# Pooled-token sums by one strided reduction for a channel block: an attention and displaced-convolution kernel on eight cores

## Chip, cores and metric

One Trainium2 chip, all 8 cores in one launch. The time is device microseconds (us) of the slowest core, from first to last instruction with what lies around it; lower is better. The verdicts on a change go by 2%.

## What is computed

The input x is 2 x 384 x 96 x 96. Layer 0 adds to x an attention block on the group-normalised x. Half of its heads attend inside 2x2 windows ("high"), the other half attend from every pixel to the 2x2-pooled tokens ("low"):

```python
def _lofi(x, Wl_q, Wl_kv, Wl_proj, bl_proj):
    q = (x.reshape(Bx, N, C) @ Wl_q)...
    xp = x.reshape(Bx, Hx // WS, WS, Wx // WS, WS, C).mean(axis=(2, 4))
    kv = (xp.reshape(Bx, M, C) @ Wl_kv)...
    attn = softmax(einsum('bhnd,bhmd->bhnm', q, k) * SCALE)
    ...
```

Layer 1 adds a displaced 5x5 depthwise convolution of the normalised result. The change touches only how the sum of the four pixels of each 2x2 window (the numerator of the mean above) is made.

## The kernel before, in words

Four cores work on each batch element: two have the role LOW (cores 0, 2, 4, 6) and two the role HIGH (1, 3, 5, 7). All run one program and branch on the role. `group_scales_and_tables` (to about 65 us) makes the statistics and weights. Then the HIGH cores run `window_attention`, and the LOW cores run `low_projections`, which writes q, k and v to DRAM. After it comes a block boundary; the LOW cores then run `global_attention` over what was written, from about 225 us to the last stages. Every core ends with `output_projection` and `displaced_convolution`.

`low_projections` (the only function that the change edits) takes the image in 6 chunks of 1536 pixels (TOK). A chunk has CT = 3 blocks of 128 channels and, for each, 384 windows (WIN) of WN = 4 pixels. The pixels are stored window-major: `normalise_piece` (L264) writes the normalised block `xn[:, ct, :]` (the trace calls it lxn) so that the four pixels of window w lie at w, w+384, w+768 and w+1152. For each chunk s:

- DVE (VectorE) normalises the next chunk's block (two instructions, L264); ACT (ScalarE) casts it to fp16 (`xh`, L691, "high part"); POOL (GpSimd) subtracts for the low part (`xl`, L715).
- DVE sums the windows of the chunk (`window_sums`, L748) into `pool4` (the trace calls it pool); ACT casts all three blocks in one instruction (`ph`, L698); DVE makes the low part (`pl`, L753).
- PE (TensorE) runs ten units in a ring of 8 banks: six q units of nine matmuls over 512 pixels, two k units, two v units (L648, L641). It begins a chunk when all xh and xl of the chunk are there, and the k units when ph and pl are there.
- ACT moves each unit out of the bank (L677, L679, L681, L683) and DVE makes the rest of q and k (L762, L765). SP saves to DRAM.

The order on each engine is written by hand. DVE: the three sums of chunk s; the rest of q0; pl; the rest of q1; normalise block 0 of chunk s+1, rest of q2; normalise block 1, rest of q3; rest of q4; normalise block 2, rest of q5; rests of k. ACT: ph of chunk s, then the moves, with the high parts of the next chunk's blocks 0, 1, 2 after the moves of q2, q3 and q5 (`AHEAD_AT = (2, 3, 5)`). POOL: only the low parts, in order. So the moves of a chunk stand on ACT behind the cast that waits for the chunk's sums.

The semaphore `summed` counts the finished instructions of the sums. Three places wait on it: ACT's cast of ph, DVE's normalise of the next chunk (which overwrites the xn that the sums read), and the chain of additions inside `window_sums`.

Of the kernel before, what the change touches and what calls it, by code (L numbers as in the profile page):

```python
# [21 lines left out]
def group_scales_and_tables(nc, x, role, to_groups, from_groups, mean_rstd, role_sb, offset, difference, taps_dram, weight, wh, wl,  # L22
# [4 lines left out]
    f32 = mybir.dt.float32  # L27
    ALU, ACT, AX = mybir.AluOpType, mybir.ActivationFunctionType, mybir.AxisListType
    P, SIZE = offset.shape[0], difference.shape[0]
# [15 lines left out]
    with ExitStack() as ctx:  # L45
# [66 lines left out]
        def wide(ap):  # L112

            return ap.unsqueeze(2).broadcast_to([SIZE, P, SIZE])

        @block.gpsimd
        def _(pool):
# [3 lines left out]
            for axis in range(2):  # L121
                if axis:

                    pool.wait_ge(masked, axis)
                nc.gpsimd.tensor_tensor(dist[:, :, :], diff[:, :].unsqueeze(1).broadcast_to([SIZE, P, SIZE]),
                                        wide(whole[:, axis, :]), ALU.add).then_inc(dist_set, 1)
                pool.wait_ge(dist_set, axis + 1)
                if axis:

                    pool.wait_ge(taps_saved, 16)  # L130
                nc.gpsimd.tensor_tensor(bell[:, :, :], dist[:, :, :], wide(rest[:, axis, :]), ALU.add).then_inc(bell_set, 1)

                pool.wait_ge(bell_done, axis + 1)
                pool.wait_ge(masked, axis + 1)
                nc.gpsimd.tensor_tensor(bell[:, :, :], bell[:, :, :], near[:, :, :], ALU.mult).then_inc(tap_done, 1)

            pool.wait_ge(w_hi_set, 1)
            pool.wait_ge(w_scaled, 1)
            nc.gpsimd.tensor_tensor(wl[:, :, :], w_stage[:, :, :], wh[:, :, :], ALU.subtract).then_inc(w_set, 1)
            pool.wait_ge(w_set, 1)  # L140

        @block.vector
        def _(dve):
            count = [0]

            def link(ins):

                count[0] += 1
                ins.then_inc(step, 1)
                dve.wait_ge(step, count[0])  # L150

            def split_offsets():
# [3 lines left out]
                o = off[:, :, :].rearrange("m p a -> m a p")  # L156
                link(v.tensor_scalar(whole[:, :, :], o, MAGIC, None, ALU.add))
                link(v.tensor_scalar(whole[:, :, :], whole[:, :, :], MAGIC, None, ALU.subtract))
# [375 lines left out]
def low_projections(nc, roles, x, x_ring, wh, wl, mean_rstd, q_dram, k_dram, v_dram):  # L534

    f32, f16 = mybir.dt.float32, mybir.dt.float16
    ALU = mybir.AluOpType
    H, D, PIX = q_dram.shape[1], q_dram.shape[2], q_dram.shape[3]
    CHUNKS, LANES, WN, IMW = 6, 128, 4, 96
    TOK = PIX // CHUNKS  # L540
    CT = x.shape[0] // LANES
# [20 lines left out]
    with ExitStack() as ctx:  # L562
        def sb(name, shape, dt=f32):
            return ctx.enter_context(nc.sbuf_tensor(name, shape, dt))

        def sem(name):
            return ctx.enter_context(nc.semaphore(name))

        xn = sb("lxn", [LANES, CT, TOK])
        xh, xl = sb("lxh", [LANES, 2, CT, TOK], f16), sb("lxl", [LANES, 2, CT, TOK], f16)  # L570
        pool4 = sb("pool4", [LANES, CT, WIN])
# [5 lines left out]
        x_loaded, xn_done, xh_done, xl_done = [sem(f"lx_loaded{i}") for i in range(2)], sem("lxn_done"), sem("lxh_done"), sem("lxl_done")  # L577
        summed, ph_done, pl_done = sem("pool_summed"), sem("ph_done"), sem("pl_done")
# [85 lines left out]
        @block.scalar  # L664
        def _(act):
            def move(s, n):
                kind, mt, i = units[n]
                u = UNITS * s + n
                act.wait_ge(unit_done, u + 1)
                src = ring_ps[:, u % RING, :]  # L670
                if s > 0 and kind == "q":

                    act.wait_ge(q_saved, 16 * 2 * MT * s)
                elif s > 0:
                    act.wait_ge(kv_saved, 16 * KV_LOADS * s)
                if kind == "q":
                    ins = nc.scalar.mul(q_st[:, mt, 0, i * BANK:(i + 1) * BANK], src[0:M, :], 1 / W_UP)  # L677
                elif kind == "k":
                    ins = nc.scalar.mul(k_st[:, mt, 0, :], src[0:M, 0:WIN], MEAN)  # L679
                elif i == 0:  # L680
                    ins = nc.scalar.mul(v_st[:, 0:2, :], src[:, 0:2 * HD].rearrange("p (a n) -> p a n", a=2), MEAN)  # L681
                else:
                    ins = nc.scalar.mul(v_st[:, 2, :], src[:, 0:HD], MEAN)  # L683
                ins.then_inc(act_evac, 1)

            def high_part(s, ct):
                act.wait_ge(xn_done, CT * s + ct + 1)
                if s >= 2:

                    act.wait_ge(unit_done, UNITS * (s - 1))  # L690
                nc.scalar.copy(xh[:, s % 2, ct, :], xn[:, ct, :]).then_inc(xh_done, 1)  # L691

            def pooled_high(s):

                act.wait_ge(summed, CT * (WN - 1) * (s + 1))
                if s > 0:
                    act.wait_ge(unit_done, UNITS * s)
                nc.scalar.copy(ph[:, :, :], pool4[:, :, :]).then_inc(ph_done, 1)  # L698

            with act.If(roles["scalar"] == LOW):  # L700
                for ct in range(CT):
                    high_part(0, ct)
                for s in range(CHUNKS):
                    pooled_high(s)
                    for n in range(UNITS):
                        move(s, n)
                        if n in AHEAD_AT and s + 1 < CHUNKS:
                            high_part(s + 1, AHEAD_AT.index(n))
# [13 lines left out]
        @block.vector  # L722
        def _(dve):
            def normalise(s, ct):
                if s >= 1:

                    dve.wait_ge(x_loaded[s % 2], 16 * CT * ((s + 1) // 2))
                if s >= 1:

                    dve.wait_ge(xh_done, CT * (s - 1) + ct + 1)  # L730
                    dve.wait_ge(xl_done, CT * (s - 1) + ct + 1)
                    dve.wait_ge(summed, (WN - 1) * CT * s)
                normalise_piece(nc, xn[:, ct, :], x_ring[:, s % 2, ct, :], mean_rstd, ct, IMW).then_inc(xn_done, 1)

            def window_sums(s, ct):
                base = (WN - 1) * (CT * s + ct)
                view = xn[:, ct, :].rearrange("p (i w) -> p i w", i=WN)
                for i in range(1, WN):
                    if i == 1:

                        dve.wait_ge(xn_done, CT * s + ct + 1)
                        if s > 0:
                            dve.wait_ge(pl_done, s)
                    else:

                        dve.wait_ge(summed, base + i - 1)
                    first = view[:, 0] if i == 1 else pool4[:, ct, :]
                    nc.vector.tensor_tensor(pool4[:, ct, :], first, view[:, i], ALU.add).then_inc(summed, 1)  # L748

            def pooled_low(s):  # L750

                dve.wait_ge(ph_done, s + 1)
                nc.vector.tensor_tensor(pl[:, :, :], pool4[:, :, :], ph[:, :, :], ALU.subtract).then_inc(pl_done, 1)  # L753

            def rest(s, n):
                kind, mt, i = units[n]
                u = UNITS * s + n

                dve.wait_ge(act_evac, u + 1)
                if kind == "q":  # L760
                    at = slice(i * BANK, (i + 1) * BANK)
                    ins = nc.vector.scalar_tensor_tensor(q_st[:, mt, 1, at], ring_ps[0:M, u % RING, :], 1 / W_UP, q_st[:, mt, 0, at],  # L762
                                                         ALU.mult, ALU.subtract)
                else:
                    ins = nc.vector.scalar_tensor_tensor(k_st[:, mt, 1, :], ring_ps[0:M, u % RING, 0:WIN], MEAN, k_st[:, mt, 0, :],  # L765
                                                         ALU.mult, ALU.subtract)
                ins.then_inc(dve_evac, 1)

            with dve.If(roles["vector"] == LOW):
                for ct in range(CT):  # L770
                    normalise(0, ct)
                for s in range(CHUNKS):
                    for ct in range(CT):
                        window_sums(s, ct)
                    for n in LOW_UNITS:
                        if n in AHEAD_AT and s + 1 < CHUNKS:
                            normalise(s + 1, AHEAD_AT.index(n))
                        if n == POOLED_AT:
                            pooled_low(s)
                        rest(s, n)  # L780
# [888 lines left out]
```

## Time and profile before

| what | value |
|---|---|
| median of 3 runs | 1860.92 us |
| lowest and highest of them | 1813.28 and 1878.58 us |
| the profiled execution | 1817.95 us |
| its span (core 0, the slowest) | 1816.2 us |
| spans of the four LOW cores | 1804.5 to 1816.2 us |
| spans of the four HIGH cores | 577.2 to 580.0 us |
| busy share of the span, core 0: PE, DVE, ACT, POOL | 89%, 82%, 63%, 77% |

The profile shows the slowest core, a LOW one. The profiled execution's own time is 1.75 us above its span. A busy share is an average over stages with different limits; the edited stage lies between about 71 and 225 us.

### The profile page before, as it was taken

What the parts mean: (1) busy time and instruction counts of PE and PEld (TensorE: products, weight loads), DVE (VectorE), ACT (ScalarE), POOL (GpSimd) and SP (SyncE); (2) the same over time, 40 slices, a digit from 0 to 9 for tenths busy, and PEclk for the clock granted to TensorE, in tenths of its full rate; (3) what the DMA queues carried; (4) which work ended last, traced back from release to release, by engine and by line L of the source; (5) the groups of instructions that cost most, each with busy time, mean ns of one, the idle gap of its engine ahead of it and who ended that gap; (6) DMA issues with size and microseconds to landing.
All of it is one profiled execution on the core that took longest, in us unless ns stands there. A gap on an engine that the chain in (4) does not pass through costs nothing. (4 is left out here: it accounts for less than half of the span.)

```text
span 1816.2 us, 28501 instructions; the slowest of 8 cores (577.2 to 1816.2 us)
## 1 busy us (share of the span) xinstructions
PE 1613.6 (89%) x10762; PEld 632.8 (35%) x10762; DVE 1485.6 (82%) x2195; ACT 1151.7 (63%) x2196; POOL 1393.5 (77%) x678
## 2 busy tenths in 40 slices
PE   0187769999999999999999999999999999998468
PEld 0154413333333333333333333333333333332147
DVE  7788688888888898898998898998888998980184
ACT  1244305667777777777777777777777777767452
POOL 3244203789998999988999999999899999889530
PEclk9998857999999999999999999999999999999788
DMA  9645315889999999999999999999999999999586
GB/s 294 220 143 170 86 35 105 181 170 192 199 200 203 197 199 198 202 198 198 201 199 196 201 207 200 199 198 195 205 201 200 201 195 195 207 200 191 119 239 149
DMA packets 110315, 339.99 MB, mean 187 GB/s; under 512 B 48602, under 2 KB 55546, under 8 KB 108922
## 3 DMA queue, kind: packets, MB, share of 16 engines
q0 software_dynamic: 46224, 252.47, 71.3%
q1 hardware_dynamic: 63722, 84.74, 16.2%
q8 instruction: 87, 1.43, 0.3%
q10 hardware_dynamic: 224, 0.88, 0.1%
q14 instruction: 58, 0.48, 0.1%
HBM read 59.72 MB, written 25.88 MB: 47 GB/s over the span
## 5 line engine op out<-in xcount | busy, mean ns | idle before, releaser
L1213 DVE TENSOR_REDUCE part_max<-max_ps 128x1 f32<-128x512 f32 (+2 forms) x1620 | 1184.9, 790 | 151.2 <-PE max_ps L1021 149.4
L1096 ACT ACTIVATE probs<-score_ps 128x512 f32<-128x512 f32 x1944 | 1000.7, 607 | 377.1 <-PE score_ps L1034 370.4
L1153 POOL TENSOR_TENSOR prob_sum<-prob_sum,probs 128x1536 f32<-128x1536 f32 x249 | 1008.2, 4049 | 6.3 <-DMA probs<-probs 6.0
L1021 PE MATMUL max_ps<-k_ring,q_ring 96*128 96x512 f16 (+1 forms) x2160 | 650.6, 369 | 33.3 <-DVE part_max L1213 14.9
L1034 PE MATMUL score_ps<-q_ring,k_ring 98*128 98x512 f16 x1944 | 650.0, 385 | 11.8 <-ACT probs L1096 5.7
L1138 POOL DMA_DIRECT2D probs<-probs x321 | 424.3, 1337 | 125.1 <-PE out_ps L1045 111.3
L1045 PE MATMUL out_ps<-probs,v_ring 128*32 128x384 f32 x5184 | 489.8, 496 | 0.0
L1034 PEld LDWEIGHTS score_ps<-q_ring,k_ring 98*128 98x128 f16 x1944 | 187.6, 97 | 507.7 <-ACT probs L1096 328.7
L1021 PEld LDWEIGHTS max_ps<-k_ring,q_ring 96*128 96x128 f16 x2160 | 209.1, 99 | 224.9 <-DVE part_max L1213 37.9
L1045 PEld LDWEIGHTS out_ps<-probs,v_ring 128*32 128x32 f32 x5184 | 136.1, 109 | 218.2 <-issue 144.8
L1153 POOL TENSOR_TENSOR prob_sum<-probs 128x1536 f32<-128x1536 f32 x36 | 125.0, 3473 | 49.2 <-issue 49.1
L715 POOL TENSOR_TENSOR lxl<-lxn,lxh 128x1536 f16<-128x1536 f32 x18 | 58.0, 3236 | 81.1 <-ACT lxh L691 81.1
L648 PE MATMUL lring_ps<-lxh,wh 128*96 128x512 f16 x108 | 46.2, 428 | 41.8 <-issue 22.6
L1161 POOL TENSOR_TENSOR o_norm<-out_sb,recip 128x384 f32<-128x384 f32 x36 | 58.6, 1628 | 9.3 <-DVE recip L1198 9.3
L1187 DVE STREAM_TRANSPOSE sum_t<-sum_sb 128x384 f32<-128x384 f32 x36 | 20.5, 570 | 50.8 <-ACT sum_sb L1111 50.8
L1111 ACT ACTIVATE sum_sb<-score_ps 128x384 f32<-128x384 f32 x36 | 17.6, 490 | 66.9 <-PE score_ps L1057 66.9
L246 PE MATMUL g_ps<-mean_sq,to_g 128*32 128x2 f32 x6 | 0.5, 192 | 57.9 <-DVE mean_sq L201 57.9
L691 ACT CAST lxh<-lxn 128x1536 f16<-128x1536 f32 x18 | 26.3, 1468 | 30.7 <-DVE lxn L264 30.7
L648 PE MATMUL lring_ps<-lxl,wh 128*96 128x512 f16 x108 | 45.5, 421 | 0.0
L648 PE MATMUL lring_ps<-lxh,wl 128*96 128x512 f16 x108 | 45.3, 419 | 0.0
L264 DVE TENSOR_SCALAR lxn<-x_ring,mean_rstd 128x768 f32<-128x768 f32 x36 | 39.2, 1134 | 6.1 <-PEq L291 6.1
L762 DVE SCALAR_TENSOR_TENSOR q_st<-lring_ps,q_st 96x512 f16<-96x512 f32 x36 | 24.5, 682 | 21.0 <-ACT q_st L677 21.0
(139 smaller groups left out, 764.4 us busy)
## 6 DMA issues: line engine op xcount, KB each, us to landing
probs<-probs POOLq DMA_DIRECT2D x321, 768.0 KB, 8.4
pieces<-x SPq DMA_DIRECT2D x9, 1536.0 KB, 20.8
x_ring<-x SPq DMA_DIRECT2D x18, 768.0 KB, 7.6
q_ring<-q_parts SPq DMA_DIRECT2D x108, 96.0 KB, 6.3
q_parts<-q_st SPq DMA_DIRECT2D x24, 288.0 KB, 3.1
attention_out<-o_norm SPq DMA_DIRECT2D x36, 192.0 KB
att_late<-attention_out SPq DMA_DIRECT2D x4, 1152.0 KB, 18.1
xb<-x_mine SPq DMA_DIRECT2D x6, 576.0 KB, 20.5
```

The source lines that it names most:

```text
L264: last = nc.vector.tensor_scalar(dst[:, dy], src[:, dy], mean_rstd[:, ct, 0:1], mean_rstd[:, ct, 1:2], ALU.subtract, ALU.mult)
L648: last = nc.tensor.matmul(ring_ps[0:M, bank, 0:width], (wh, wl)[a][:, ct, col + mt * M:col + (mt + 1) * M], moving, start=m == 0, stop=m = ...
L691: nc.scalar.copy(xh[:, s % 2, ct, :], xn[:, ct, :]).then_inc(xh_done, 1)
L715: nc.gpsimd.tensor_tensor(xl[:, s % 2, ct, :], xn[:, ct, :], xh[:, s % 2, ct, :], ALU.subtract).then_inc(xl_done, 1)
L1021: last = nc.tensor.matmul(max_ps[:, b, to:to + n], q_ring[0:3 * D, t % SLOTS, qb * LANES:(qb + 1) * LANES], k_ring[0:3 * D, t // CHUNKS % ...
L1034: nc.tensor.matmul(score_ps[:, n % SCORE_BANKS, :], k_ring[0:3 * D + 2, t // CHUNKS % 2, kb * LANES:(kb + 1) * LANES], q_ring[0:3 * D + 2, ...
L1045: last = nc.tensor.matmul(out_ps[quarter * D:(quarter + 1) * D, 0:QUARTER], v_ring[:, t // CHUNKS % 2, kb * D:(kb + 1) * D], slot(t, kb)[: ...
L1096: nc.scalar.activation(probs[:, kb % RING, at:at + BANK], score_ps[:, n % SCORE_BANKS, :], ACT.Exp, scale=SCALE).then_inc(drained, 1)
L1138: pool.dma_start(slot(t, 2 * pair), slot(t, 2 * pair + 1), accum_op=ALU.add).then_inc(paired[turn % 3], 16)
L1153: nc.gpsimd.tensor_tensor(whole, first, slot(t, 2 * pair), ALU.add).then_inc(adds_done, 1)
L1161: nc.gpsimd.tensor_tensor(o_norm[:, :], out_sb[:, t % 2, :], recip[:, :], ALU.mult).then_inc(o_ready, 1)
L1213: nc.vector.tensor_reduce(out, src, AX.X, ALU.max).then_inc(last_read if ends_tile(g) else max_read, 1)
```

## The change

For each channel block, the three chained additions (out = pixel 0 + pixel 1, then + pixel 2, then + pixel 3, each over 384 windows, each waiting for the one before) become one `tensor_reduce` over a view of the same buffer in which the four pixels of a window are the innermost axis. The view reads elements that lie 384 floats (1536 bytes) apart. The two waits ahead of the first addition stay ahead of the reduction; the two between the additions go. `summed` now counts one for each block.

```diff
@@ low_projections
-    ALU = mybir.AluOpType
+    ALU, AX = mybir.AluOpType, mybir.AxisListType
@@ pooled_high
-                act.wait_ge(summed, CT * (WN - 1) * (s + 1))
+                act.wait_ge(summed, CT * (s + 1))
@@ normalise
-                    dve.wait_ge(summed, (WN - 1) * CT * s)
+                    dve.wait_ge(summed, CT * s)
@@ window_sums
-                base = (WN - 1) * (CT * s + ct)
-                view = xn[:, ct, :].rearrange("p (i w) -> p i w", i=WN)
-                for i in range(1, WN):
-                    if i == 1:
-
-                        dve.wait_ge(xn_done, CT * s + ct + 1)
-                        if s > 0:
-                            dve.wait_ge(pl_done, s)
-                    else:
-
-                        dve.wait_ge(summed, base + i - 1)
-                    first = view[:, 0] if i == 1 else pool4[:, ct, :]
-                    nc.vector.tensor_tensor(pool4[:, ct, :], first, view[:, i], ALU.add).then_inc(summed, 1)
+
+                dve.wait_ge(xn_done, CT * s + ct + 1)
+                if s > 0:
+                    dve.wait_ge(pl_done, s)
+                nc.vector.tensor_reduce(pool4[:, ct, :], xn[:, ct, :].rearrange("p (i w) -> p w i", i=WN), AX.X, ALU.add).then_inc(summed, 1)
```

## Rows read from the trace of the kernel before

**Rows 1.** Spans and granted TensorE clock of the cores
```profile
core 0: 1816.2 us, clock 0.955
core 2: 1804.5 us, clock 0.961
```

**Rows 2.** Timeline of DVE, core 0, one chunk boundary: start us, us, engine, line, operation
```profile
122.31 3.46 DVE L264 TENSOR_SCALAR lxn<-x_ring,mean_rstd 128x768 f32<-128x768 f32 x1
...
127.69 1.02 DVE L765 SCALAR_TENSOR_TENSOR k_st<-lring_ps,k_st 96x384 f16<-96x384 f32 x2 [1.33 <-ACT k_st L679]
128.63 2.22 DVE L748 TENSOR_TENSOR pool<-lxn 128x384 f32<-128x384 f32 x1
130.88 1.15 DVE L748 TENSOR_TENSOR pool<-pool,lxn 128x384 f32<-128x384 f32 x2
...
137.05 0.69 DVE L762 SCALAR_TENSOR_TENSOR q_st<-lring_ps,q_st 96x512 f16<-96x512 f32 x1 [1.71 <-ACT q_st L677]
137.66 1.34 DVE L753 TENSOR_TENSOR pl<-pool,ph 128x1152 f16<-128x1152 f32 x1
...
139.53 1.26 DVE L264 TENSOR_SCALAR lxn<-x_ring,mean_rstd 128x768 f32<-128x768 f32 x2
```

**Rows 3.** Timeline of ACT, core 0, the same boundary
```profile
125.80 1.47 ACT L691 CAST lxh<-lxn 128x1536 f16<-128x1536 f32 x1 [4.23 <-DVE lxn L264]
127.18 0.85 ACT L679 ACTIVATE k_st<-lring_ps 96x384 f16<-96x384 f32 x2
...
135.38 1.15 ACT L698 CAST ph<-pool 128x1152 f16<-128x1152 f32 x1 [6.75 <-DVE pool L748]
...
140.82 1.47 ACT L691 CAST lxh<-lxn 128x1536 f16<-128x1536 f32 x1 [1.97 <-DVE lxn L264]
```

**Rows 4.** Timeline of POOL, core 0, the same boundary and the next
```profile
118.81 6.54 POOL L715 TENSOR_TENSOR lxl<-lxn,lxh 128x1536 f16<-128x1536 f32 x2 [11.93 <-ACT lxh L691]
127.35 3.09 POOL L715 TENSOR_TENSOR lxl<-lxn,lxh 128x1536 f16<-128x1536 f32 x1 [2.00 <-ACT lxh L691]
142.37 6.54 POOL L715 TENSOR_TENSOR lxl<-lxn,lxh 128x1536 f16<-128x1536 f32 x2 [11.93 <-ACT lxh L691]
```

**Rows 5.** Timeline of PE, core 0: first k matmul, and the next chunk's first
```profile
120.16 0.33 PE L648 MATMUL lring_ps<-ph,wh 128*96 128x384 f16 x1
...
130.54 0.63 PE L648 MATMUL lring_ps<-lxh,wh 128*96 128x512 f16 x1 [5.06 <-issue]
```

**Rows 6.** The line of the additions, core 0: ns min/median/max, first and last start
```profile
L748 DVE TENSOR_TENSOR pool<-pool,lxn x36: 557/558/3328, 81.0 to 205.5; 128x384 f32<-128x384 f32 x36
```

**Rows 7.** Lines of DVE reductions on core 1, a HIGH core: ns min/median/max
```profile
L495 DVE TENSOR_REDUCE win_out<-prod_v x18: 5496/5532/5593, 114.3 to 446.6; 128x768 f32<-128x3072 f32 x18
L505 DVE TENSOR_REDUCE scores<-prod_s x18: 3352/3353/3353, 92.5 to 430.4; 128x96 f32<-128x3072 f32 x18
L508 DVE TENSOR_REDUCE win_max<-scores x18: 318/322/324, 95.9 to 433.8; 128x24 f32<-128x96 f32 x18
```

**Rows 8.** Timeline of DVE, core 1, beside a busy POOL
```profile
234.31 0.32 DVE L508 TENSOR_REDUCE win_max<-scores 128x24 f32<-128x96 f32 x1
234.66 2.35 DVE L510 TENSOR_TENSOR scores<-scores,win_max 128x96 f32<-128x96 f32 x1
236.93 5.53 DVE L495 TENSOR_REDUCE win_out<-prod_v 128x768 f32<-128x3072 f32 x1
242.39 0.30 DVE L515 TENSOR_REDUCE win_sum<-probs_e 128x24 f32<-128x96 f32 x1
```

**Rows 9.** Timeline of POOL, core 1, the same time
```profile
227.63 9.26 POOL L455 TENSOR_TENSOR hxl<-hxn,hxh 128x1536 f16<-128x1536 f32 x2
```

**Rows 10.** Timeline of DVE, core 0, chunk 0: first addition
```profile
77.53 3.44 DVE L748 TENSOR_TENSOR pool<-lxn 128x384 f32<-128x384 f32 x1
```

**Rows 11.** Timeline of ACT, core 0: chunk 0, then the last chunk
```profile
90.88 0.59 ACT L677 ACTIVATE q_st<-lring_ps 96x512 f16<-96x512 f32 x1 [0.97 <-PE lring_ps L648]
...
211.37 0.59 ACT L677 ACTIVATE q_st<-lring_ps 96x512 f16<-96x512 f32 x1 [1.35 <-PE lring_ps L648]
```

## The prediction

> **What bounds the kernel now.** I read the spans of the cores first: the four LOW cores carry the time (1804.5 to 1816.2 us), the HIGH ones end at 577 to 580 us and branch past the edited function, so only the LOW cores count [rows 1]. The page's chain that ended last names only lines of the last stages; so whether the edited stage counts has to be read from its own timelines. The stage lies at 71 to 225 us and everything in the global attention behind it starts from the q, k and v that it stores; nothing of a LOW core's later work runs beside it. A microsecond on the stage's own path is a microsecond of the end.
>
> What sets the pace inside the stage is a loop over a chunk, and it repeats: POOL starts a chunk's first pair of low parts at 118.81 and the next chunk's at 142.37, a period of 23.56 us [rows 4]. Following it engine by engine: the sums end just before ACT's cast of ph at 135.38, which had ACT idle 6.75 us waiting for DVE's pool [rows 3]. Behind the cast ACT moves q0, DVE makes its rest at 137.05, then pl at 137.66, q1, and at 139.53 the normalise of the next chunk's block 0 [rows 2]. ACT's high part follows at 140.82, 0.03 us behind it [rows 3], and POOL's pair of low parts at 142.37 [rows 4]. One period back, that pair ran 118.81 to 125.35 [rows 4], and DVE's second half-normalise of block 2, issued at 122.31, took 3.46 us to 125.77, where both halves of block 0 take 1.26, and ended 0.4 us behind POOL's pair [rows 2]. Then ACT's high part at 125.80 (idle 4.23 for that normalise) and the k moves at 127.18 [rows 3], DVE's k rests at 127.69, and the sums at 128.63 [rows 2], which closes the loop. No step of it waits for PE: PE began the chunk only at 130.54, when POOL's third low part (127.35 to 130.44) was done [rows 4, 5]. So the nine additions lie wholly on the loop.
>
> **What is removed.** Nine additions a chunk. One takes 557 ns when nothing holds it, and its longest took 3328 [rows 6]. The first of a chunk takes 2.22 us, from 128.63 to 130.85, and ends 0.41 us behind POOL's third low part, which ran from 127.35 to 130.44 [rows 2, 4]: an addition with two SBUF inputs is held while POOL's subtraction runs, some 1.67 us here. From the start of the first addition to ph's cast it is 135.38 - 128.63 = 6.75 us [rows 2, 3]. Less 0.03 us of hand-over, the block of nine costs the loop 6.72 us a chunk.
>
> **What is added.** Three reductions, each reading 1536 floats in groups of four that lie 1536 bytes apart, writing 384. This exact shape is not in the trace, but its kin are, on a HIGH core [rows 7]. L505 reduces 3072 floats that lie side by side: 3353 ns, so 3353 - 3072/0.96 = 153 ns fixed and 1.042 ns an element. (That line fixes only the sum of the two; the split is the one at which an element takes the same time as in an addition: 557 ns for 384 is 157 fixed.) L495 reduces the same 3072 in groups of four lying 768 bytes apart: 5532 ns, so (5532 - 153)/3072 = 1.751 ns an element. L508, 96 floats in groups of four lying 24 bytes apart, takes 322 ns: (322 - 153)/96 = 1.76 ns. So a strided element costs 1.75 ns at 24 and at 768 bytes alike. I take that for 1536 bytes: 1536 x 1.751 + 153 = 2843 ns for one. The next may start 0.07 us before the end of the one before, since blocks do not wait for each other (L495 of 5.53 us started 5.46 us ahead of the next instruction [rows 8]): 2 x 2.77 + 2.84 = 8.38 us for the three.
>
> Bounds for one reduction: below, the rate of L505, 1536 x 1.042 + 153 = 1.75 us (three: 5.1 us); above, I allow two steps of 1.042 ns an element, 3.35 us (three: 9.9 us), since the stride is twice the longest one seen. I stay at 2.84, since both strided rows give the same rate.
>
> Is a reduction held by POOL as the additions are? On core 1 POOL is busy from 227.63 to 236.89 [rows 9]. In that time L508, a reduction, takes 0.32 us, its usual length; the subtraction L510 right behind it, with two SBUF inputs, takes 2.35 us and ends at 237.01, with POOL's work [rows 8]. So the reduction isn't held and starts at once. Were it held, the 1.7 us would stay.
>
> **A rule against the rate.** The Trainium skill ("VectorE: DVE Perf Modes", the section on the perf-mode tier table) says that tensor_reduce has only the one-element-a-cycle program; the same page, in its section on the TRN2 errata, gives a fp32 addition 151 fixed cycles beside one an element, at 0.96 GHz. An estimate by that page would be (1536 + 151)/0.96 = 1757 ns for the reduction whatever the stride, 0.09 us more than three additions. The contiguous L505 agrees with it (3357 by the formula, 3353 measured), the strided L495 doesn't (5532) [rows 7]. [...] The row decides.
>
> **The sum.** A chunk in the steady loop: 8.38 - 6.72 = +1.66 us. Which chunks count: the sums of chunk s delay the normalise of chunk s+1, so those of chunks 0 to 4 are on the path.
>
> Chunk 0 is another case. Its first addition starts at 77.53 and is held 3.44 us [rows 10]; three unheld reductions would end at 77.53 + 8.38 = 85.9 and ph be cast by about 87.1 (1.15 us for the cast [rows 3]). Then PE leads: ACT's move of q1 at 90.88 waited for PE already [rows 11], so DVE's rest of q1, now behind the sums and pl, can come only a few tenths earlier. I count -0.3 us, an estimate (lower bound -0.6, if POOL's three subtractions are also less disturbed).
>
> The last chunk has no normalise behind it, and ACT waits 1.35 us for PE at 211.37, and so for each later q unit [rows 11]: 1.7 us more in the sums is taken up by these idle times. I count nothing; 1.7 us if that cover fails. In the steady chunks pl, ready at about 115.4 (one period before 139.0 [rows 2]), has 4.7 us before the first k matmul at 120.16 [rows 5], so a delay of 1.66 does not hold PE.
>
> Sum: 4 x 1.66 - 0.3 = +6.3 us. The waits between additions and six instructions a chunk go, but their cost is already within the 6.72. PE's wait at a chunk's start grows by 1.66 us to 6.7; its matmuls start each chunk slow already (0.63 us for the first of a chunk [rows 5]), and it isn't the bound there, so I give that no price. Against its own time the profiled execution would be 1817.95 + 6.3 = 1824 us. The median of the runs shown is 1860.92, within 1813 to 1879; the difference carries over: 1860.92 + 6.3 = 1867 us. A measurement of this kernel tells about 2% (37 us) from no change; this is 0.3%.
>
> **The rivals.**
>
> *Unit rate, faster.* The four-element stride is cheap here: a reduction takes 1.75 us, three take 1.68 + 1.68 + 1.75 = 5.11. Without the hold the loop gives back 6.72 - 5.11 = 1.61 us a chunk, 4 x -1.61 - 0.3 = -6.7 us: 1811 for the profile, 1854 for the median. It decides from the point where a reduction costs less than 2.29 us ((6.72 + 0.14)/3), 1.39 ns an element. For it speaks L505 and the rule above; against it L495 and L508. Chance 0.14.
>
> *Dearer stride.* 3.35 us a reduction: 9.9 - 6.72 = 3.2 a chunk, +12.5 us, median 1873. Nothing shows it; only the doubled stride lets it in. Chance 0.08.
>
> *Held all the same.* The strided reduction waits for POOL as the additions do: 8.38 + 1.7 - 6.72 = 3.4 a chunk, +13 us, median 1874. L508 beside POOL speaks against it [rows 8]. Chance 0.06.
>
> *Taken up later.* The later sums are covered by idle time, as in the last chunk, or lost in the global attention: within 2 us of nothing, median 1861. Against it: in the steady loop every hand-over is under 0.1 us. What speaks for it is that cores 0 and 2 differ by 11.7 us in span with the same work [rows 1], twice the forecast. Chance 0.10.
>
> **How the numbers follow.** Forecast 0.62, rivals 0.14, 0.08, 0.06 and 0.10. All give medians from 1854 to 1874. The mechanism's own range is that; the runs of the same kernel lie 65 us apart, and this scatter is much wider than the change, so the range for the measured time is 1816 to 1884. Every case is within 2%; I leave 0.02 for faster and 0.03 for slower by more, for something that I don't see.
>
> **What would show it.** Right: L748 as a tensor_reduce, 18 times, at about 2.84 us with minimum and maximum close together, starting without a hold; ACT's idle before ph at about 8.4 us in place of 6.75; POOL's pairs 25.2 us apart in place of 23.56; the memsets of the global attention starting about 6 us later. Wrong: durations near 1.75 or above 3.2 us; a first reduction of each chunk longer than the other two; a period that hasn't grown by what the sums have.

## The result, and the profile after

| what | before | after |
|---|---|---|
| median of 19 runs | 1817.48 us | 1822.25 us |
| ratio of the two, 95% interval | 1 | 1.0029 [1.0018, 1.0040] |
| span of the profiled execution, slowest core | 1816.2 us (core 0) | 1820.5 us (core 4) |

The change costs 0.3%, about 5.3 us; by the 2% bound that is the same time. In some executions the cores of a die show a lower granted clock and the time is some per cent longer; the ratio leaves these out, and two of the three runs shown ahead of the prediction (1861 and 1879 us) were such, so that their median, 1860.92, lay 43 us above that of 19 runs.

The changed line on core 4 of the kernel after (name of the form, count, ns min/median/max, first and last start), in the place of [rows 6]:

```profile
L740 DVE TENSOR_REDUCE pool<-lxn x18: 2759/2770/2807, 79.9 to 211.6; 128x384 f32<-128x1536 f32 x18
```

The timeline of DVE over one chunk boundary, the answer to [rows 2]:

```profile
105.24 1.02 DVE L757 SCALAR_TENSOR_TENSOR k_st<-lring_ps,k_st 96x384 f16<-96x384 f32 x2 [1.33 <-ACT k_st L679]
106.18 8.14 DVE L740 TENSOR_REDUCE pool<-lxn 128x384 f32<-128x1536 f32 x3
116.04 0.69 DVE L754 SCALAR_TENSOR_TENSOR q_st<-lring_ps,q_st 96x512 f16<-96x512 f32 x1 [1.71 <-ACT q_st L677]
```

ACT's cast of ph, the answer to [rows 3], and POOL's subtractions at three boundaries, the answer to [rows 4]:

```profile
139.36 1.15 ACT L698 CAST ph<-pool 128x1152 f16<-128x1152 f32 x1 [8.19 <-DVE pool L740]
```

```profile
96.21 6.69 POOL L715 TENSOR_TENSOR lxl<-lxn,lxh 128x1536 f16<-128x1536 f32 x2 [10.21 <-ACT lxh L691]
104.90 3.10 POOL L715 TENSOR_TENSOR lxl<-lxn,lxh 128x1536 f16<-128x1536 f32 x1 [2.00 <-ACT lxh L691]
121.35 6.54 POOL L715 TENSOR_TENSOR lxl<-lxn,lxh 128x1536 f16<-128x1536 f32 x2 [13.35 <-ACT lxh L691]
146.35 6.54 POOL L715 TENSOR_TENSOR lxl<-lxn,lxh 128x1536 f16<-128x1536 f32 x2 [13.36 <-ACT lxh L691]
```

What to see: the 18 reductions have nearly one length, 2.76 to 2.81 us, though the first of each chunk starts at a time (106.18) when POOL is subtracting (104.90 to 108.00). No reduction is held. The three take 8.14 us, where the nine additions, with the first of them held by POOL's subtraction, took 6.72. ACT waits 8.19 us for them in place of 6.75, which is 1.44 more; POOL's pairs start 146.35 - 121.35 = 25.00 us apart in place of 23.56, which is 1.44 more. In the steady chunks each microsecond of the sums is one of the period.

The stage as a whole goes from the first normalise to the first memset of the global attention. Its two ends in the rows of DVE, kernel after, core 4:

```profile
73.56 6.41 DVE L264 TENSOR_SCALAR lxn<-x_ring,mean_rstd 128x768 f32<-128x768 f32 x6 [6.74 <-PEq L291]
...
232.44 1.98 DVE L1224 MEMSET k_ring<- 2x2304 f16 x1 [6.13 <-PEq L562]
```

and kernel before, the same core:

```profile
70.25 6.41 DVE L264 TENSOR_SCALAR lxn<-x_ring,mean_rstd 128x768 f32<-128x768 f32 x6 [5.78 <-PEq L291]
...
224.75 1.98 DVE L1232 MEMSET k_ring<- 2x2304 f16 x1 [6.12 <-PEq L562]
```

That is 158.88 us against 154.50, 4.4 us more. The other LOW cores, each compared with itself in the same way: 5.2 us more on core 0, 7.0 on core 2, 4.6 on core 6. The mean of the four is 5.3 us, as much as the time grew by. (That the stage also starts 3.3 us later on core 4 is scatter ahead of it, where nothing was changed: on core 2 the first normalise starts at 70.59 before and at 70.61 after, and on core 4 it starts at 73.70 in a later kernel that sums by additions.) By parts, on core 4, from the starts of POOL's subtractions: chunk 0 to 1, 19.79 us in place of 21.20, -1.41; the next period 25.14 in place of 23.55, +1.59; three more of 25.00 in place of 23.56, +4.34; from the last pair to the memset -0.14. Sum +4.4. The four periods in the middle are alike on all cores (+6.0 in all); the two ends differ by core: chunk 0 from -0.4 to -1.9 us, the last stretch from -0.1 to +1.5.

### The profile page after: what moved, and what is told of

It reads as the page before. It is cut to its first block and busy times, and to the rows that moved or that the text cites. A ratio compares the mean times of both kernels' runs of the same rounds, so it can differ in the third digit from the quotient of the medians.

```text
span 1820.5 us, 28465 instructions; the slowest of 8 cores (579.4 to 1820.5 us)
## 1 busy us (share of the span) xinstructions
PE 1610.6 (88%) x10762; PEld 632.3 (35%) x10762; DVE 1493.0 (82%) x2159; ACT 1151.4 (63%) x2196; POOL 1393.4 (77%) x678
## 5 line engine op out<-in xcount | busy, mean ns | idle before, releaser
L740 DVE TENSOR_REDUCE pool<-lxn 128x384 f32<-128x1536 f32 x18 | 49.0, 2773 | 0.0
```

Of the source, the lines that this page charges most:

```text
L740: nc.vector.tensor_reduce(pool4[:, ct, :], xn[:, ct, :].rearrange("p (i w) -> p w i", i=WN), AX.X, ALU.add).then_inc(summed, 1)
```

## The experiments

All ratios are to the kernel before, run on the same chip. Periods are those between POOL's pairs of subtractions in the steady chunks. The stage goes from the first normalise to the first memset of the global attention; the figure is the mean of the four LOW cores, which differ by up to 2.3 us within one kernel. By the 2% bound only the doubled sums are slower and the rest are the same; the intervals tell smaller differences.

| kernel | ratio [95%] | period, us | stage, us |
|---|---|---|---|
| before | 1 | 23.56 | 153.9 |
| after | 1.0029 [1.0018, 1.0040] | 25.00 | 159.2 |
| groups side by side | 0.9954 [0.9937, 0.9972] | 21.9, some to 23.0 | 147.7 |
| every reduction twice | 1.0293 [1.0250, 1.0336] | 33.49 | 207.1 |
| reduction first, then additions | 0.9972 [0.9954, 0.9989] | 22.92 | 150.8 |
| additions first, then reduction | 1.0038 [1.0019, 1.0058] | 24.60 | 159.4 |
| sums of blocks 0, 1 early, reductions | 1.0020 [1.0007, 1.0033] | 23.6 to 24.1 | 156.1 |
| the same order, additions | 1.0098 [1.0080, 1.0116] | 25.4 to 27.0 | 169.3 |
| normalises and sums early, reductions | 0.9896 [0.9878, 0.9914] | 19.0 to 19.4 | 132.9 |
| the same order, additions | 1.0001 [0.9983, 1.0019] | 22.6 to 23.4 | 154.3 |
| the same, reductions but block 2 | 0.9867 [0.9832, 0.9902] | 19.0 to 20.2 | 132.0 |

The kernel with another distance in each chunk ran once (1815.52 us) and has no ratio; only the lengths of its reductions are read.

### What the stride costs

```diff
-nc.vector.tensor_reduce(pool4[:, ct, :], xn[:, ct, :].rearrange("p (i w) -> p w i", i=WN), AX.X, ALU.add)
+nc.vector.tensor_reduce(pool4[:, ct, :], xn[:, ct, :].rearrange("p (w i) -> p w i", i=WN), AX.X, ALU.add)
```

> The changed kernel, its reductions over four neighbouring floats in place of four that lie 384 apart: as many reads and writes, other groups, so pooled tokens, k and v are not the reference's. Theory S (a strided read costs 1.7 ns an element, a read side by side 1.04): a reduction falls from 2.77 us to 1.68 to 1.75, the three of a chunk from 8.15 to about 5.1, the chunk's period from 25.0 to about 21.9 us, the time to about 6 us under the kernel before (ratio 0.996). Rival G (the surplus is the price of a group of four or of its output, whatever the stride): 2.77 us, 25.0 us and a ratio of 1.003 stay.

The line on core 4:

```profile
L740 DVE TENSOR_REDUCE pool<-lxn x18: 1735/1739/1740, 80.5 to 199.1; 128x384 f32<-128x1536 f32 x18
```

Same number of reads, writes and groups, and 1.74 us in place of 2.77; three take 5.06, most periods are 21.9 us and the time falls 0.46% below the kernel before. So the surplus is the stride's, and rival G falls. This kernel sums four neighbours and not the four pixels of a window, so it isn't a replacement; it shows that with the pixels of a window side by side the same instruction would have been a gain.

The second kernel of this kind gives every chunk its own distance between the four floats of a group.

```diff
+step = (1, 2, 4, 8, 32, 384)[s]
+groups = xn[:, ct, :].rearrange("p (a i b) -> p a b i", i=WN, b=step)
...                      # the reduction reads groups
```

> The changed kernel, with another distance between the four floats of a group in each chunk: 1, 2, 4, 8, 32 and 384 floats (4, 8, 16, 32, 128 and 1536 bytes); pooled tokens are not the reference's but in the last chunk. Theory S (cost by stride, with a step where a read leaves the 16 bytes of the one before, as the Trainium skill has it in SBUF - State Buffer, Door 1): 1.74 us at 4 and 8 bytes, near 2.77 from 16 bytes on. Rival W (it grows with the distance): 1.74 at 4, rising step by step to 2.77 at 1536.

The line's reductions chunk by chunk, one answer for each chunk's stretch of time, core 2:

```profile
L742 DVE TENSOR_REDUCE pool<-lxn x3: 1735/1736/1739, 79.3 to 82.6; 128x384 f32<-128x1536 f32 x3
L742 DVE TENSOR_REDUCE pool<-lxn x3: 1737/1739/1739, 106.1 to 109.4; 128x384 f32<-128x1536 f32 x3
L742 DVE TENSOR_REDUCE pool<-lxn x3: 2852/2856/2857, 128.0 to 133.5; 128x384 f32<-128x1536 f32 x3
L742 DVE TENSOR_REDUCE pool<-lxn x3: 2853/2854/2858, 153.2 to 158.8; 128x384 f32<-128x1536 f32 x3
L742 DVE TENSOR_REDUCE pool<-lxn x3: 2754/2766/2771, 178.5 to 183.8; 128x384 f32<-128x1536 f32 x3
L742 DVE TENSOR_REDUCE pool<-lxn x3: 2766/2774/2778, 203.5 to 208.8; 128x384 f32<-128x1536 f32 x3
```

A step and no slope: 1.74 us at distances of 4 and 8 bytes, 2.86 at 16 and 32, 2.77 at 128 and 1536. Each distance stands in a chunk of its own, but the chunk doesn't matter: with 1536 bytes in all six, the 18 reductions of the kernel after took 2.76 to 2.81. Rival W falls. The Trainium skill ("SBUF — State Buffer", the section "Door 1: The DMA port swizzle") says that full bandwidth needs at least two hits in a 16-byte line; the trace agrees: 1.74 us at 8 bytes, where two of a group's floats can still share a line, and 2.86 at 16, where none can.

### Whether the sums are on the path

```diff
+nc.vector.tensor_reduce(pool4[:, ct, :], ...).then_inc(summed, 1)
+dve.wait_ge(summed, 2 * (CT * s + ct) + 1)
 nc.vector.tensor_reduce(pool4[:, ct, :], ...).then_inc(summed, 1)
```

The counts in the two other waits on `summed` are doubled with it (left out here; the kernels of the next section change them likewise).

> The changed kernel with every reduction made twice. Theory L (sums lie wholly on the loop of the chunk, and a microsecond of the stage is one of the end): the period grows by about 8.2 us to 33.2, four periods by 33 us, chunk 0 and the last chunk, which had cover, by about 4 to 8 us each; time 45 to 50 us over the kernel before, ratio about 1.026. Rival U (a later stage takes up what this stage loses): the period grows as said, but the time by less than half of it, ratio under 1.013.

POOL's pairs of two neighbouring chunks, core 2:

```profile
136.53 6.52 POOL L715 TENSOR_TENSOR lxl<-lxn,lxh 128x1536 f16<-128x1536 f32 x2 [21.88 <-ACT lxh L691]
...
170.02 6.53 POOL L715 TENSOR_TENSOR lxl<-lxn,lxh 128x1536 f16<-128x1536 f32 x2 [21.87 <-ACT lxh L691]
```

33.49 us apart, 8.49 more than with the reductions once. The stage grows by 47.9 us (207.1 - 159.2) and the time by 0.0264 of 1817 us, 48 us: nothing behind the stage takes any of it up. Theory L holds, U falls. Chunk 0 lost 7.2 us and the last stretch 6.9 (means of the four cores) of the 8.49 that each got, so their cover is only one to two microseconds deep. It was enough for most of the change's 1.44 in the last stretch (+0.6 in the mean), but it isn't a reserve.

### The hold

Two kernels with the same instructions in other order: block 0 of each chunk by the reduction and 1 and 2 by additions, or block 2 by the reduction and 0 and 1 by additions.

```diff
+if ct in (0,):          # in the other kernel: (2,)
+    nc.vector.tensor_reduce(pool4[:, ct, :], ...).then_inc(summed, 1)
+    return
 for i in range(1, WN):
     ...
     nc.vector.tensor_tensor(pool4[:, ct, :], first, view[:, i], ALU.add).then_inc(summed, 1)
```

> Block 0 of each chunk by the reduction, blocks 1 and 2 by additions. Theory H (an addition is held while POOL subtracts, a reduction is not): the reduction starts at once, takes 2.77 us and outlasts POOL's subtraction, the additions behind it take 0.56 each; sums of a chunk about 6.0 us, period about 22.9 us against 23.56 before, ratio about 0.998. Rival F (the first instruction of the sums is 1.7 us late whatever it is): first reduction near 4.4 us, sums 7.7, period about 24.5, ratio 1.002.

> The same instructions as with the reduction first, in the other order: blocks 0 and 1 by additions, block 2 by the reduction. Theory H: the first addition is held (2.2 us), five of 0.56, then 2.77: sums about 7.8 us, period about 24.7, ratio about 1.002; 1.8 us a chunk between the two orders, all of it the hold. Rival F: both orders alike.

DVE, reduction first, core 6:

```profile
129.97 2.78 DVE L741 TENSOR_REDUCE pool<-lxn 128x384 f32<-128x1536 f32 x1
132.67 0.54 DVE L749 TENSOR_TENSOR pool<-lxn 128x384 f32<-128x384 f32 x1
133.25 1.15 DVE L749 TENSOR_TENSOR pool<-pool,lxn 128x384 f32<-128x384 f32 x2
```

DVE, reduction last, core 0:

```profile
132.78 2.22 DVE L749 TENSOR_TENSOR pool<-lxn 128x384 f32<-128x384 f32 x1
135.03 1.15 DVE L749 TENSOR_TENSOR pool<-pool,lxn 128x384 f32<-128x384 f32 x2
...
137.75 2.79 DVE L741 TENSOR_REDUCE pool<-lxn 128x384 f32<-128x1536 f32 x1
```

POOL's third subtraction at these places, first in the one kernel, then in the other:

```profile
128.69 3.10 POOL L715 TENSOR_TENSOR lxl<-lxn,lxh 128x1536 f16<-128x1536 f32 x1 [2.00 <-ACT lxh L691]
131.50 3.09 POOL L715 TENSOR_TENSOR lxl<-lxn,lxh 128x1536 f16<-128x1536 f32 x1 [2.00 <-ACT lxh L691]
```

In both kernels the first instruction of the sums starts 1.28 us into POOL's subtraction. The reduction takes its usual 2.78 us there, and the first addition behind it, at 132.67, finds POOL done (131.79) and takes 0.54. The addition in that place takes 2.22, to 135.00, 0.41 us behind POOL's end. The periods are 22.92 and 24.60 us: 1.7 us between two orders of the same work, all of it the hold. With the reduction first the kernel is ahead of the kernels before and after: 0.9972. Rival F falls.

### Other places for the sums

Here the sums of the next chunk's blocks 0 and 1 move behind the rest of q3; block 2 stays at the chunk's end. One kernel has reductions, the other additions.

```diff
+                for ct in range(CT):        # ahead of the loop over the chunks
+                    window_sums(0, ct)
...
-                    for ct in range(CT):
-                        window_sums(s, ct)
                     for n in LOW_UNITS:
                         ...
                         rest(s, n)
+                        if s + 1 < CHUNKS:
+                            for ct in {3: (0, 1), 7: (2,)}.get(n, ()):
+                                window_sums(s + 1, ct)
```

> The reductions kept, the sums of the next chunk's blocks 0 and 1 moved to DVE's place behind the rest of q3, beside POOL's first two subtractions; block 2 stays at the chunk's end. Theory H: reductions run unheld there; only 2.8 us of sums stay ahead of ph, PE's first unit then leads, and the period falls from 25.0 to between 21.3 and 22.5 us; ratio to the kernel before about 0.996. Rival D (DVE has no room there, the next normalise comes as much later): period stays near 25.

> The same order with the three additions a block of the kernel before. Theory H: beside POOL's subtractions each addition waits for one of them, and DVE reaches the normalise of block 2 about 3 us later than with reductions: period 24 to 25.5 us, slower than with reductions in the same order by 2 us a chunk or more, though additions were the faster ones in the old order; ratio about 1.002. Rival N (additions cost 1.67 a block wherever they stand): period 1 us a block shorter than with reductions, under 21.5 us, ratio 0.994 or less.

ACT of the kernel with reductions, core 2, behind the cast of ph:

```profile
135.17 1.15 ACT L698 CAST ph<-pool 128x1152 f16<-128x1152 f32 x1 [2.81 <-DVE pool L740]
138.37 0.59 ACT L677 ACTIVATE q_st<-lring_ps 96x512 f16<-96x512 f32 x1 [2.05 <-PE lring_ps L648]
141.02 0.59 ACT L677 ACTIVATE q_st<-lring_ps 96x512 f16<-96x512 f32 x1 [2.05 <-PE lring_ps L648]
```

DVE of the kernel with additions, core 0:

```profile
124.34 2.69 DVE L748 TENSOR_TENSOR pool<-lxn 128x384 f32<-128x384 f32 x1
127.06 3.92 DVE L748 TENSOR_TENSOR pool<-pool,lxn 128x384 f32<-128x384 f32 x2
130.91 0.55 DVE L748 TENSOR_TENSOR pool<-lxn 128x384 f32<-128x384 f32 x1
```

With reductions the period was to fall to 21.3 to 22.5 us and the ratio to 0.996; the period fell only to 24.0 and the ratio is 1.0020, so this expectation missed. The wait for the sums did shrink (2.81 us), but PE stood behind it: ACT now waits 2.05 us each for q0 and q1, since PE begins the chunk at 134.29 after 4.39 us without work and its matmuls take 0.63 us up to 139.7 before they take 0.38. The rest is DVE's: with the two reductions in front of it the normalise of block 2 starts at 128.25, 0.8 us behind POOL's pair (121.09 to 127.49), where it used to stand ready. With additions in that place the first two are held 2.1 and 2.8 us, and the period is 25.4 to 27.0, longer even than expected (24 to 25.5, and a ratio of 1.002 where 1.0098 was measured); the stage is 13 us longer than with reductions, where in the old place additions made it 5.3 us shorter. Rival N falls; which instruction is cheaper depends on what POOL does beside it.

The last group also moves the normalises (and ACT's high parts) from q2, q3, q5 to q0, q1, q3, so that POOL and PE get the next chunk's blocks sooner.

```diff
-    AHEAD_AT = (2, 3, 5)
+    AHEAD_AT = (0, 1, 3)
...
+                            for ct in {1: (0,), 2: (1,), 5: (2,)}.get(n, ()):
+                                window_sums(s + 1, ct)
```

> Reductions, sums of the next chunk behind the rests of q1, q2 and q5, and the normalises (with ACT's high parts) at q0, q1 and q3 in place of q2, q3 and q5. Theory L (the loop is a chain of hand-overs, no engine is full): the period falls to DVE's own work, about 19.5 us (POOL 9.6, PE 17 to 18.5), 4 us a chunk under the kernel before, about 18 us in all; ratio about 0.990. Rival E (an engine is near its limit already): period not under 22 us.

> The earlier order (normalises at q0, q1, q3; sums of the next chunk behind the rests of q1, q2 and q5), but with the three additions a block of the kernel before in place of the reduction. It tells the share of the new order from that of the reduction. Theory H: POOL subtracts while the sums of blocks 0 and 1 run, additions wait for it one by one, period about 22 us against 19.0 with reductions; ratio between 0.998 and 1.003. Rival N (the order alone brings the gain, additions are the cheaper ones): period 18 us or less, ratio under 0.988.

DVE with reductions, core 2, the sums of blocks 0 and 1:

```profile
131.72 2.84 DVE L740 TENSOR_REDUCE pool<-lxn 128x384 f32<-128x1536 f32 x1
134.46 0.69 DVE L754 SCALAR_TENSOR_TENSOR q_st<-lring_ps,q_st 96x512 f16<-96x512 f32 x1
135.06 2.82 DVE L740 TENSOR_REDUCE pool<-lxn 128x384 f32<-128x1536 f32 x1
```

The same sums by additions, core 2:

```profile
116.54 2.85 DVE L748 TENSOR_TENSOR pool<-lxn 128x384 f32<-128x384 f32 x1
119.43 3.92 DVE L748 TENSOR_TENSOR pool<-pool,lxn 128x384 f32<-128x384 f32 x2
```

The whole stage with reductions (us; busy PE, PEld, DVE, ACT, POOL with counts; granted clock; DMA share; GB/s), core 2:

```profile
72.70:204.56 131.86, 105.92 (x594) 67.75 (x594) 109.21 (x108) 62.01 (x86) 63.67 (x19) 0.98 0.56 171
```

and of the kernel before, core 0:

```profile
71.20:225.37 154.17, 113.69 (x594) 70.76 (x594) 117.61 (x144) 61.47 (x86) 58.55 (x19) 0.91 0.48 146
```

The stage is 21 us shorter (20.4 to 21.6, each core against itself) and the time 1.04% (19 us) lower; theory L holds again and rival E falls. DVE is now busy 17.61 of the 19.04 us from 110.69 to 129.73 (core 2), so the period has come down to little more than its work. With additions in the same order all of it is lost (1.0001, period 22.6 to 23.4, somewhat longer than the 22 expected): block 0's additions take 6.7 us beside POOL (116.54 to 123.28), where a reduction takes 2.84. So the gain needs both, the order and an instruction that POOL doesn't hold. PE's granted clock over the stage reads 0.98 of full speed in place of 0.91, and its busy time falls by 7.8 us for the same 594 matmuls. In the kernel before PE rests 5.06 us ahead of 130.54, and from 132 to 134 us the clock reads 0.51, the lower level (1.2 of 2.4 GHz). With the earlier order (core 2) its rests are 1.0 to 2.1 us, and behind all but one of them the clock reads 1.00; behind the one that ends at 143.84 it falls to 0.50 (146 to 148 us).

The third kernel of this order gives block 2 to additions and also moves that block's sums from behind the rest of q5 to behind the rests of k:

> The earlier order; reductions for blocks 0 and 1 where POOL is busy, the three additions for block 2, placed behind the rests of k, where POOL is idle. Theory H: those additions run unheld in about 1.7 us in place of 2.8, DVE has 1.1 us a chunk less to do and the period falls from 19.0 to about 18; ratio about 0.987. Rival P (the cast of ph, which now waits for them, heads the chain of the next chunk): period 19 to 20, ratio 0.990 or more.

ACT's cast of ph in it, core 4:

```profile
125.14 1.15 ACT L698 CAST ph<-pool 128x1152 f16<-128x1152 f32 x1 [2.48 <-DVE pool L749]
```

Those additions ran with little hold (the first 0.93 us, the others 0.56), but the period stayed at 19.0 to 19.2 us on this core (a few single periods on other cores are longer), where theory H had about 18: it missed, and the period is as rival P had it. DVE's work in a period did fall, from 17.61 to 17.04 us (109.25 to 128.23), so its own work alone doesn't set the period. P's mechanism is in accord with the row (the cast waits 2.48 us for the sums, 2.22 in the kernel with reductions alone), but no run takes that wait away, so what holds the period at 19 us stays open. The ratio, 0.9867, is what H had and below P's 0.990; its interval overlaps that of 0.9896, so the runs don't tell the two kernels apart.

## Why the prediction was right or wrong

- **The time, 1867 us and 1816 to 1884: wrong by its base.** The step that failed is "the difference carries over: 1860.92 + 6.3 = 1867 us". The median of the three runs shown was no level to add to: over 19 runs this kernel stands at 1817.48, 43 us lower, and the profiled execution, at 1817.95, and the lowest run, at 1813.28, pointed there. The prediction's other sum, 1824 us against that execution, stands 2 us from the measured 1822. The range was stretched over the runs' scatter for the same reason, so that 1822.25 lies in it tells nothing of the change.
- **The difference, +6.3 us: right in sign and near in size** (+5.3 [3.3, 7.3] by the ratio, and +5.3 in the stage, mean of the four cores). Three of its terms were mis-sized and partly cancel: the reduction (0.9 us too high in sum), chunk 0 (0.9 too high) and the last stretch (0.6 too low); the first steady period adds another 0.15.
- **A reduction of 2.84 us:** 2.77. The rate came from strides of 24 and 768 bytes; at 128 and 1536 it is (2.77 - 0.153)/1536 = 1.70 ns an element in place of 1.75. Three take 8.14 us in place of 8.38, and a chunk costs +1.44 us in place of +1.66. That makes the sum 0.9 us too high.
- **Chunk 0, -0.3 us and no lower than -0.6:** -1.2 in the mean of the cores, and below -0.6 on three of four. PE leads there once ph is early, as said, but how early its matmuls get short (0.63 to 0.38 us) differs by core: 4.6 us after its first matmul on core 0, 6.0 on core 2, 3.8 on core 4 and 2.9 on core 6, with 20.07, 20.85, 19.79 and 19.30 us from POOL's first subtraction to the next pair. Before, with the sums in the lead, it was 21.2 on every core. So the term is -0.4 to -1.9 us, and is the smaller the longer PE's matmuls stay slow.
- **The first steady period, taken as the others:** +1.59 to +1.66 where 1.44 is the rule; 0.15 us of it is POOL's pair in the chunk before (6.69 in place of 6.54).
- **Not held by POOL:** right (2.76 to 2.81 us for all 18), and shown by the two orders.
- **Wholly on the loop, one for one to the end:** right, shown by the doubled sums.
- **The last chunk takes it up:** right within 0.6 us on three cores (-0.1, +0.3 and +0.6), but not on core 2 (+1.5; what differs there isn't known), and not for 8.5 (+6.9).
- **The rivals:** unit rate fell at 1536 bytes but describes the kernel with neighbours well (its -6.7 us lies within the measured -8.4 [-11.4, -5.1]). Dearer stride, held all the same, and taken up later all fell.

## What to carry to other kernels

Three instructions made one is no gain in itself: count the elements read and price them at the distance at which they lie (here 1.70 to 1.76 ns an element from 16 bytes on, against 1.04 at 4 and 8). Ask of each DVE instruction whether GpSimd can hold it: the dearer one that isn't held belongs beside GpSimd's work, the cheaper one where GpSimd rests. And take the base of a predicted time from the profiled execution when few runs are shown and they lie far apart.

## What was not expected of the hardware

- The reduction is a little dearer at 16 and 32 bytes (2.86 us) than at 128 and 1536 (2.77). No run here tells why.
- The hold seems to go both ways. In the earlier order with reductions POOL's pair of subtractions that starts at 129.73 takes 7.50 us in place of 6.54; DVE's low part of the pooled tokens (pl, two SBUF inputs) runs within it, from 129.85 to 131.20. No run tests this.
- In chunk 0 PE's first matmuls take 0.63 us while the granted clock of that stretch reads 1.00 (83.1 to 89.3 us on core 2 of the kernel after); at the start of the second chunk of the kernel before, with matmuls of the same 0.63 us, it reads 0.50 (108 to 110 us). What sets the length of the slow stretch, 2.9 to 6.0 us between the cores of one execution, stays open.
